# A cross-attention and mixture-of-experts kernel: routed row numbers by products of 0/1 matrices instead of scatters

## The diff under test

The scatters into `slot_rows`, the table itself and its way back are gone. A token's place is split into a block (part of 128 rows) and a lane. VectorE writes two 0/1 tables by comparisons, six columns of tokens at a time (eleven chunks), GpSimd multiplies one of them by row numbers, TensorE adds their products up in PSUM, and VectorE sums the chunks into `found`, from which `tok` and `yrow` are made. Gates are stored behind the rows of `ln_rows` (1,032 bytes a row instead of 1,024) and come with the gathered rows. The two partial sums of squares of a weight half are added by TensorE (two matmuls) instead of VectorE and one matmul, and ScalarE makes them one bank earlier. Row stores, the last norms and parts of the routing are moved among the beats; `stage` and `rout` change roles for the weight halves.

```diff
-            return 0 if h == HALF - 1 else h % 3
+            return 1 if h == HALF - 1 else (1, 0, 2)[h % 3]
...
-        CHOOSE, COUNT, PLACES, SPLIT, TILES = 2, 8, 9, 12, 15
+        CHOOSE, COUNT, PLACES, SPLIT, TILES = 2, 6, 7, 13, 40
+        NORMS, STORES = COUNT, BANKS
+        GATE = SPLIT + 3
+        GATES_OUT = GATE + 2
+        LIST0 = SPLIT + 5
...
+        LIST = list_beats()
+        MADE = [n - 3 for n in LIST]
+        LISTED = LIST[-1] + 1
...
-                for z in range(stored, min(stored + 2, NT)):
-                    store_rows(z)
-                stored = min(stored + 2, NT)
-            sp.wait_ge(sm["scat"], 16 * 2 * NT)
-            sp.wait_ge(sm["z_done"], NT)
-            sp.wait_ge(sm["places_ready"], 1)
-            sp.dma_start(slot_rows, slot_dram.rearrange("(j p) a -> j (p a)", p=P)).then_inc(sm["slot_in"], 16)
+                if n >= STORES:
+                    for z in range(stored, min(stored + 2, NT)):
+                        store_rows(z)
+                    stored = min(stored + 2, NT)
+                if n == GATES_OUT:
+                    sp.wait_ge(sm["gate_done"], 2)
+                    sp.dma_start(rows_dram.rearrange("(i p) c -> p i c", p=P)[:, :, D:ROW],
+                                 gates[:, :, :]).then_inc(sm["gate_st"], 16)
...
-            def scatter(q):
-                k, i = divmod(q, NT)
-                pool.indirect_dma_start(slot_dram, bass.IndirectOffsetOnAxis(slot_u[:, k, i:i + 1], 0),
-                                        tokf[:, k, i, :], None).then_inc(sm["scat"], 16)
...
+            def blocks_of(c):
+                qs = picks(c)
+                high, low = (of_block[c % 2][:, 0:len(qs), HALVES * a:HALVES * (a + 1)] for a in range(2))
+                pool.wait_ge(sm["is_block"], c + 1)
+                pool.tensor_tensor(high, low, each(lane[:, 1 + qs[0]:2 + qs[-1]], qs, HALVES), ALU.mult)                    .then_inc(sm["list_step"], 1)
+                pool.wait_ge(sm["list_step"], c + 1)
+                pool.tensor_scalar(low, low, row_no[:, :], 0.0, ALU.mult, ALU.add).then_inc(sm["of_block_ready"], 1)
...
             def sum_squares(h):
-                pe.wait_ge(sm["norm_ready"], h + 1)
+                pe.wait_ge(sm["raw_sq"], 2 * h + 2)
...
-                pe.matmul(pRoute[:, 0:1], ones_b[:, :], norm_b[:, h % 2:h % 2 + 1], start=True, stop=True)\
-                    .then_inc(sm["all_sq"], 1)
+                for j in range(2):
+                    last = pe.matmul(pRoute[:, 0:1], ones_b[:, :], psq[:, h % 2, j:j + 1], start=(j == 0), stop=(j == 1))
+                last.then_inc(sm["all_sq"], 1)
...
+            def list_rows(c):
+                pe.wait_ge(sm["in_block_ready"], c + 1)
+                pe.wait_ge(sm["of_block_ready"], c + 1)
+                pe.wait_ge(sm["scale_ready"], summed[0])
+                if c > 0:
+                    pe.wait_ge(sm["list_read"], c)
+                last_pick = len(picks(c)) - 1
+                for t in range(last_pick + 1):
+                    last = pe.matmul(pRoute[:, 0:2 * HALVES], in_block[c % 2][:, t, :], of_block[c % 2][:, t, :],
+                                     start=(t == 0), stop=(t == last_pick))
+                last.then_inc(sm["list_ps"], 1)
...
-                    if k % 4 in (1, 2) and k // 4 + 1 < HALF:
-                        raw_squares((k // 4 + 1) // 2, (k // 4 + 1) % 2, k % 4 - 1)
+                    if k % 4 < 2 and k // 4 + 1 < HALF:
+                        raw_squares((k // 4 + 1) // 2, (k // 4 + 1) % 2, k % 4)
...
-                if 4 <= n < 8:
-                    for q in range(3 * (n - 4), min(3 * (n - 4) + 3, 11)):
+                if NORMS <= n < NORMS + 2:
+                    for q in range(6 * (n - NORMS), min(6 * (n - NORMS) + 6, 11)):
                         newton(LAST_GROUP, q)
...
+            def in_blocks(c):
...
+                if c >= 2:
+                    dve.wait_ge(sm["list_ps"], c - 1)
+                qs = picks(c)
+                mine = slice(qs[0], qs[-1] + 1)
+                dve.tensor_tensor(of_block[c % 2][:, 0:len(qs), HALVES:2 * HALVES], wide(iot[:, :], qs, HALVES),
+                                  each(block_f[:, mine], qs, HALVES), ALU.is_equal).then_inc(sm["is_block"], 1)
+                dve.tensor_tensor(in_block[c % 2][:, 0:len(qs), :], wide(lane[:, :], qs, P),
+                                  each(lane_f[:, mine], qs, P), ALU.is_equal).then_inc(sm["in_block_ready"], 1)
...
+            def row_gates(tau):
+                j = tau - SH1
+                at, n_ = 2 * j, len(parts(tau))
+                dve.wait_ge(rows_in[j % 2], 32 * (j // 2) + 16 * n_)
+                link(dve.tensor_tensor(picked[:, j % 2, 0:n_, :], xg[:, j % 2, 0:n_, D:ROW], choice[:, at:at + n_, :],
+                                       ALU.mult))
+                dve.tensor_reduce(tab[:, 2, 1 + at:1 + at + n_], picked[:, j % 2, 0:n_, :], AX.X, ALU.add)\
+                    .then_inc(sm["gate_read"], 1)
...
                         for k in beat_banks(n_):
                             weight_low(k)
+                        route(n_)
                         last_norms(n_)
-                        route(n_)
```

More of the change, by code:

```diff
@@ L57, in sem @@
             return es.enter_context(nc.semaphore(name))
-        rows_dram = nc.dram_tensor("ln_rows", [NT * P, 2 * D], F16, kind="Internal").ap()
+        ROW = D + 2
+        rows_dram = nc.dram_tensor("ln_rows", [NT * P, ROW], F32, kind="Internal").ap()
         sum_dram = nc.dram_tensor("expert_sums", [NT * P + HALVES * P, D], F32, kind="Internal").ap()
-        slot_dram = nc.dram_tensor("slot_rows", [HALVES * P, 2], F32, kind="Internal").ap()
         wts = sb("wts", [P, NS, SLOT], F16)
         xres = sb("xres", [P, NT, D], F32)
-        stage = sb("stage", [P, 2048], F32)
+        stage = sb("stage", [P, 2048 + 8], F32)
         rout = sb("rout", [P, 2048], F32)
@@ L95, in xattn_moe_kernel @@
         yrow = sb("yrow", [P, HALVES], U32)
-        slot_u = sb("slot_u", [P, 2, NT], U32)
-        tokf = sb("tokf", [P, 2, NT, 2], F32)
-        gates = tokf[:, :, :, 1]
+        gates = sb("gates", [P, NT, 2], F32)
+        lane = sb("lane", [P, P], F32)
+        row_no = sb("row_no", [P, 1], F32)
         wflat = wts[:, :, :].rearrange("p s n -> p (s n)")
@@ L167, in raw_half @@
             if raw_place(h) < 2:
-                return (stage, rout)[raw_place(h)][:, :]
+                return (stage, rout)[raw_place(h)][:, 0:2048]
             return EARLY_ROOM if h < 14 else LATE_ROOM
@@ L179, in xattn_moe_kernel @@
               for a in (3072, 3584)]
-        xg = stage[:, 0:1024].bitcast(F16).rearrange("p (u h d) -> p u h d", u=2, h=2)
-        ybuf = stage[:, 1024:2048].rearrange("p (u n) -> p u n", u=2)
+        xg = stage[:, 0:4 * ROW].rearrange("p (u h d) -> p u h d", u=2, h=2)
+        ybuf = stage[:, 4 * ROW:4 * ROW + 1024].rearrange("p (u n) -> p u n", u=2)
+        assert 4 * ROW + 1024 == 2048 + 8
         GROW = 8
@@ L216, in xattn_moe_kernel @@
         assert o + HALVES + E <= 5120
-        gate_rows = stats[:, :, :].rearrange("p i s -> p (i s)")[:, 0:HALVES]
+        per_stat = stats[:, :, :].rearrange("p i s -> p (i s)")
+        choice = per_stat[:, 0:2 * HALVES].rearrange("p (j k) -> p j k", k=2)
+        picked = per_stat[:, 2 * HALVES:2 * HALVES + 8].rearrange("p (u h k) -> p u h k", u=2, h=2)
         iot = sb("iot", [P, HALVES], F32)
@@ L220, in xattn_moe_kernel @@
         ioe = sb("ioe", [P, E], F32)
-        slot_rows = lgm[:, :, :].rearrange("p i s -> p (i s)")[0:HALVES, 0:2 * P]
+        PICKS = 6
+        CHUNKS = -(-2 * NT // PICKS)
+        in_block = [routing[:, 384 * u:384 * (u + 1)].bitcast(BF16).rearrange("p (q n) -> p q n", q=PICKS)
+                    for u in range(2)]
+        split = routing[:, 768:1024].rearrange("p (a q) -> p a q", a=4)
+        block_f, block_i, lane_i, lane_f = (split[:, a, :] for a in range(4))
+        wide = PICKS * HALVES
+        of_block = [routing[:, 1024 + wide * u:1024 + wide * (u + 1)].bitcast(BF16)
+                    .rearrange("p (q n) -> p q n", q=PICKS) for u in range(2)]
+        assert 1024 + 2 * wide <= 2048
+        found = work[:, 4256:4256 + 2 * HALVES]
+        no_row = work[:, 4256 + 2 * HALVES:4256 + 3 * HALVES]
+        assert 4256 + 3 * HALVES <= 4096 + HALVES * E
         ps = [es.enter_context(nc.psum_tensor(f"bank{i}", [P, 512], F32)) for i in range(8)]
@@ L248, in xattn_moe_kernel @@
         grow_in = [sm[f"grow_in{i}"] for i in range(GROW)]
-        CONSTANTS = 9
+        CONSTANTS = 10
         block = es.enter_context(nc.Block())
@@ L271, in xattn_moe_kernel, with bank_shared, list_beats, wide @@
         LAST_GROUP = NT // GROUP - 1
-        TURN = BANKS * SH1 - 3
-        GATE = 9
-        CHOOSE, COUNT, PLACES, SPLIT, TILES = 2, 8, 9, 12, 15
-        assert not any(k % 4 == 3 for k in beat_banks(COUNT))
+        CHOOSE, COUNT, PLACES, SPLIT, TILES = 2, 6, 7, 13, 40
[3 more added lines that the diff above has]
```

(139 more changed lines are left out.)

31 lines of the change are left out of this document (12 added, 19 removed).

## The program it belongs to

```python
x = x + xattn(ctx, ctx, layernorm(x))            # Wk, Wv, Wq, Wo
z = layernorm(x).reshape(4096, 256)
shared = silu(z @ shared_w1.T) @ shared_w2.T
g, idx = top_k(z @ gate_w.T, 2); g = softmax(g)
gates = zeros(4096, 8).at[rows, idx].set(g)
h = einsum('td,ehd->teh', z, experts_w1)
e = einsum('teh,edh->ted', silu(h), experts_w2)
out = x + shared + einsum('ted,te->td', e, gates)
```

## Baseline

| what | value |
| --- | --- |
| median of three runs | 741.11 us (740.35 to 743.62) |
| the profiled execution's own time | 742.14 us |
| its span in the profile | 740.4 us |
| TensorE (PE) busy | 693.7 us, 94% |
| VectorE (DVE) busy | 363.5 us, 49% |
| ScalarE (ACT) busy | 435.7 us, 59% |
| GpSimd (POOL) busy | 316.5 us, 43% |

### One profiled run, no edit

One profiled execution on the slowest core, in us unless ns is written; L12 is line 12 of the kernel. 1 busy time (PEld: TensorE's weight loads), 2 busy tenths in 40 slices (PEclk: granted clock), 3 DMA queues, 4 the chain that ended last, 5 costly groups with the idle time before them and its releaser, 6 DMA issues.

```text
span 740.4 us, 17298 instructions
## 1 busy us (share of the span) xinstructions
PE 693.7 (94%) x5994; PEld 608.4 (82%) x5994; DVE 363.5 (49%) x852; ACT 435.7 (59%) x774; POOL 316.5 (43%) x320
## 2 busy tenths in 40 slices
PE   5989998887898989799999999999999999999988
PEld 5868887766797978588888888888888888877877
DVE  4447787887765655343333333333333333333374
ACT  2148788785798967355555555555555555555543
POOL 2000478170774752325544554455445544533200
PEclk9799999999999999899999999999999999999999
DMA  8920242443599750224444444444444444453395
GB/s 273 372 75 1 86 115 94 150 136 121 81 151 118 133 77 9 72 46 77 74 79 76 83 70 76 80 80 72 77 75 79 76 76 79 73 63 45 50 294 187
DMA packets 107312, 74.99 MB, mean 101 GB/s; under 512 B 62466, under 2 KB 102273, under 8 KB 107233
## 3 DMA queue, kind: packets, MB, share of 16 engines
q1 hardware_dynamic: 82096, 39.47, 22.5%
q0 software_dynamic: 15680, 18.69, 16.4%
q10 hardware_dynamic: 9456, 15.73, 8.6%
HBM read 38.33 MB, written 22.03 MB: 82 GB/s over the span
## 4 chain that ended last, share of the span: by engine, by line
PE 76%; issue 8%; POOL 5%; DMA 4%; DVE 3%; ACT 3%; SPq 1%; ACTq 0%; POOLq 0%; DVEq 0%
PE bank L796 33%; PE bank L812 33%; POOL wts L508 2%; PE bank L746 2%; POOL wts L513 2%; ACT wts L911 1%; PE bank L653 1%; PE bank L710 1%; DMA ln_rows<-wts 1%; POOL wts L515 1%; PE bank L728 1%; DMA wts<-in_L_xattn_Wo_dram 1%; PE bank L641 1%; DMA stage<-expert_sums 1%; ACT wts L998 1%
## 5 line engine op out<-in xcount | busy, mean ns | idle before, releaser
L796 PE MATMUL bank<-work,wts 128*128 128x256 f16 (+1 forms) x2640 | 314.0, 268 | 12.1 <-DMA work<-stage 4.9
L812 PE MATMUL bank<-wts,work 128*128 (+1 forms) x2472 | 306.6, 274 | 4.9 <-DVE xres L1477 2.7
L796 PEld LDWEIGHTS bank<-work,wts 128*128 (+1 forms) x2640 | 249.0, 98 | 44.5 <-issue 8.5
L1057 ACT ACTIVATE work<-bank,tab 128x512 f32<-128x512 f32 (+1 forms) x220 | 143.7, 659 | 226.4 <-PE bank L796 220.5
L812 PEld LDWEIGHTS bank<-wts,work 128*128 128x128 f16 x2472 | 239.2, 98 | 39.3 <-issue 3.8
L1503 DVE SCALAR_TENSOR_TENSOR work<-work,tab 128x512 f16<-128x512 f32 x192 | 144.4, 752 | 199.5 <-ACT work L1062 199.3
L563 POOL DMA_INDIRECT expert_sums<-stage,yrow x71 | 123.5, 1739 | 185.3 <-DVE stage L1487 164.4
L1062 ACT ACTIVATE work<-work,tab 128x512 f16<-128x512 f32 (+1 forms) x220 | 151.6, 694 | 6.8
L552 POOL DMA_INDIRECT stage<-ln_rows,tok x71 | 70.5, 993 | 37.4 <-issue 21.0
L524 POOL DMA_INDIRECT slot_rows<-tokf,slot_u x64 | 63.5, 992 | 51.3 <-issue 33.9
L508 POOL TENSOR_SCALAR wts<-xres,lgm,rstd 128x256 f32<-128x256 f32 x32 | 19.5, 608 | 103.0 <-DVE rstd L1239 103.0
(11 more groups left out here) (209 smaller groups left out, 457.0 us busy)
## 6 DMA issues: line engine op xcount, KB each, us to landing
stage<-in_L_ffn_experts_w_dram ACTq DMA_DIRECT2D x6, 1024.0 KB
rout<-in_L_ffn_experts_w_dram ACTq DMA_DIRECT2D x5, 1024.0 KB
xres<-in_x_dram SPq DMA_DIRECT2D x4, 1024.0 KB, 10.6
expert_sums<-wts SPq DMA_DIRECT2D x4, 1024.0 KB, 10.7
ln_rows<-wts SPq DMA_DIRECT2D x32, 128.0 KB, 1.8
wts<-in_L_ffn_experts_w_dram ACTq DMA_DIRECT2D x4, 1024.0 KB
out_dram<-xres SPq DMA_DIRECT2D x16, 256.0 KB, 4.5
rout<-expert_sums SPq DMA_DIRECT2D x8, 256.0 KB, 3.9
```

What stands on the lines that cost most here:

```text
L796: last = pe.matmul(pH[g][:, r * R + at:r * R + at + w], w1_part(part, sw, k, c * P, P), xT[tau % 2][:, sx, k, at:at + w], start=first, sto ...
L812: last = pe.matmul(pY[:, h * D:(h + 1) * D], hring[:, g, sh, r * R + h * P:r * R + (h + 1) * P], w2_part(off[h] if isinstance(off, tuple) ...
L1057: halves(tau, lambda o_, i_, q, c: act.activation(o_, i_, ACT.Silu, scale=tab[:, q, c:c + 1]), sring[:, g % 2, :], pH[g][:, :], 0).then_in ...
```

## Forecast, written ahead of the run

The prediction took TensorE to bound the kernel: 741 us, less 21 us of removed waits and slow clock, plus 9 us of added work and waits, gives 729 us, range 719 to 740.

## On the chip

The edit saved 0.68% of the run time.

The changed kernel takes 735.18 us (median of five runs, 733.18 to 739.35) beside 741.11 us; the ratio is 0.9932, with a 95% interval of 0.9903 to 0.9961. In a second set of ten runs it took 735.05 us beside 740.77 us, ratio 0.9917 (0.9875 to 0.996). So it is faster by 5.7 to 5.9 us, half of the forecast. The profiled execution took 735.18 us, its span is 733.4 us.

What follows compares the result with a forecast made beforehand.

Steps and rivals of the forecast that it cites:

- The turn: Change to the routed tiles: gather before it saves 4.9 us plus 2.4 of slow clock, less about 1: 6 us.
- The squares: Shared beats: adding squares on TensorE, one bank earlier, takes 9 us of 12.6 us of TensorE's waits for VectorE.
- The stores: Before tile 3's transposes: last group's row stores leave SyncE's queue, saving 4.9 us plus 1.4 of slow clock: 6 us.
- The cost: Work added inside the shared stage: list matmuls about 4 us, square sums 1 us, TensorE waits 4 us: 9 us.
- The load of the last weight half: Feared case: ScalarE's earlier squares wait for a load issued one beat before; with VectorE's delays 745 us; slower: 0.08.
- each new wait would halve the clock: Same feared case: each wait behind VectorE's chunks or ScalarE's earlier squares also halves the clock; 745 us results.

## Review

### Why the prediction was half right

The forecast was 729 us: 21 us of stalls won, 9 us of new work and waits paid. The kernel took 735 us. Beats below are the steps of the twelve shared tiles, 0 to 47; the turn to the routed tiles follows. The old and the changed kernel were each traced in two executions; two numbers for one stretch are these two.

**The turn: right.** I said that an earlier list takes the gather out of the turn, worth 6 us with about 1 us left for the expert tables. Beats 47 to 51 took 12.1 us instead of 17.9 in both pairs of traces, and TensorE idles 1.46 us behind those tables.

**The squares: the step that failed.** "I take 9 of the 12.6 us": TensorE waited 12.6 us, in seven pieces, for VectorE's addition of squares, and I priced these waits by their length in the trace, as if nothing stood behind them. With the squares' part put alone into the old kernel all 12.6 us of those waits vanished, and beats 0 to 51 became 3.6 us shorter (196.2 to 192.6). TensorE reached the next obstacles sooner: its wait for row transposes grew from 4.9 to 7.5 us, that for weight evictions from 1.2 to 4.6.

**The stores: same fault, smaller.** I took 6 us for the row stall, where the transposes of a tile's rows stood behind row stores in SyncE's queue and TensorE waited 4.9 us for them. With the stores moved alone in the old kernel the stall vanished and beats 9 to 16 lost 4.2 us, but the waits for squares grew from 12.6 to 14.0 us, and beats 0 to 51 gained 1.3 us. The two parts overlap in time; together with the routing steps that the change moves, beats 0 to 16 gained 4.3 and 6.3 us in the changed kernel. That is 9.9 us won in beats 9 to 16 and 3.7 to 5.6 lost in beats 0 to 9, most of it in beats 4 to 9, where the counting of the tokens now stands; I had put nothing down for moving it, and no run moved it alone.

**The cost: right in size, by luck.** I forecast 9 us for the list beside the shared beats: TensorE's products in full, and waits for VectorE. Beats 16 to 47 took 114.2 us in the changed kernel and 105.5 in the old one with the squares alone: 8.7 us. But this is a sum of unlike parts: 7.2 us lost in beats 16 to 20 and 8.8 in beats 20 to 36, and 7.2 won in beats 36 to 47, where the old kernel with the squares alone still waited 2.8 us for a weight eviction and 1.5 for the list read back from DRAM. In beats 20 to 36 TensorE is busy 95% of the time and VectorE 80%: one product for each chunk instead of six gave 0.1 us, comparisons cut to almost nothing gave 2.8, both gave 5.5 of 59.9. The loss at beats 16 to 20 is a term that I had put at nothing: there the exponential of the gates was moved from beat 9. The chain of it, by the timeline of the changed kernel (start us, us, engine, line; in brackets the idle time before and what ended it):

```profile
184.45 1.28 ACT L1094 ACT_TABLE_LOAD   x1
...
186.00 1.28 ACT L1116 ACT_TABLE_LOAD   x1
...
190.23 0.66 PE L790 MATMUL bank<-identf,wts 128*128 128x128 f32 x4 [2.27 <-DVE wts L1238]
...
191.45 0.59 DVE L1440 TENSOR_TENSOR wts<-iot,wts 128x426 bf16<-128x426 f32 x1
...
191.97 0.95 DVE L1442 TENSOR_TENSOR wts<-lane,wts 128x768 bf16<-128x768 f32 x1
...
192.83 0.30 DVE L1449 COPY work<-bank 128x142 f32<-128x142 f32 x1
...
193.28 0.19 PE L806 MATMUL bank<-psq,ones_b 128*128 128x1 bf16 x2 [2.40 <-DVE work L1449]
193.34 2.72 PE L846 MATMUL bank<-work,wts 128*128 128x256 f16 x12
```

Two table loads hold ScalarE, so evictions come late and TensorE waits 2.27 us; then the sum of squares waits 2.40 us for VectorE to read the first chunk out of the shared PSUM bank, behind the next chunk's comparisons; then twelve matmuls take 2.72 us, at a granted clock of 0.50 (1.2 GHz). With the exponential back at beat 9 these beats took 15.2 us instead of 21.6, at the full clock, and beats 9 to 16 took 1.5 us more; beats 16 to 47 then took 107.4 us, 0.8 more than in the old kernel. The times of that kernel, 735.0 us, show no gain over the changed one. The Trainium skill, "ScalarE: Activation LUTs", section "What ACT_TABLE_LOAD costs", gives about 1,283 ns for a load; the trace's 1.28 us agrees.

**The load of the last weight half: no harm.** I feared that ScalarE's earlier squares would wait for it. ScalarE did, 1.34 us, but TensorE stood idle for only 0.09 us in all of beats 36 to 47. I also wrote that each new wait would halve the clock. That is not so: in the changed kernel the twelve matmuls behind a wait of 2.03 us took 2.77 us (beat 5), those behind one of 2.33 us took 1.47 (beat 7).

**The main cause of the measured outcome:** the stalls that the change removes are real (beats 0 to 16 gained 4.3 and 6.3 us, the turn 5.8), but the squares and the row stall, priced at 15 us, gave only 3.6 and 1.3 us to beats 0 to 51 when each was removed alone, and the row list and the steps moved for it gave 7.6 and 6.9 us back in beats 16 to 47, with 1.5 and 1.8 us at the end. Of that loss 6.1 to 6.4 us lay at beats 16 to 20 and left them when the exponential of the gates went back to beat 9. From the first shared beat on this leaves 1.0 and 3.4 us in two pairs of traces. The runs differ by 5.9 and 5.7 us, with intervals of about 3 to 7 and 3 to 9. The part between stays open. In the two pairs 6.0 and 2.2 us lie before that beat, where kernels with the same code ahead of it began it anywhere from 114.8 to 121.2 us, by the clock they were granted. Three traces with the old code there begin it at 118.3 us on average, six with the new at 117.8: no sign that the change makes the full clock likelier in the set-up, but too few to rule it out.

### What to carry to other kernels

A wait's length, with the slow clock behind it, is what its removal can bring at most: look for the next thing on which the same engine would wait, and price the change by a stretch of beats, not by the wait. Where two engines share the limit of a stretch, cut both before judging either. Price a step that is only moved, too: a pair of table loads stops an in-order engine, and cost some 6 us in one place and 1.5 in another, though the runs as a whole did not show the difference. And compare stretches from a mark behind the set-up, since its clock alone moved these traces by 6 us.

### What the runs showed of the hardware

The set-up's clock varied with no change of code: beat 0 began at 114.8 to 121.2 us in three traces with the old code ahead of it, at 115.2 to 120.5 in six with the new, the later the lower the clock granted from 30 to 45 us (0.94 at 114.8 us, 0.69 at 121.2). From beat 0 to the end, two executions of the same old kernel agreed within 0.1 us (619.2 us each), two of the changed one differed by 2.4 us (618.2 and 615.8).

VectorE's low half, 0.75 us for 512 elements (median), took up to 1.15 us in beats 20 to 36 of the changed kernel, where the six of sixteen that took over 0.85 us each began while GpSimd was at one of its two operations of a chunk; the one that began at 193.05 us took 1.18, beside a multiplication of GpSimd from 192.13 to 193.68. With VectorE's comparisons cut to almost nothing that multiplication took 0.91 us instead of 1.55 (medians). The Trainium skill, "SBUF — State Buffer", section "SBUF: two separate sides", says that a VectorE operation with two SBUF inputs and a GpSimd operation that reads SBUF lock each other out of a shared port. The overlaps and the shorter multiplication fit that; no run here took GpSimd's work away.
